# Making U two graphs ahead and spreading si by two DRAM transfers in place of TensorE transposes

**Profile.** One profiled execution on the slowest core, in us unless ns is written; L12 is line 12 of the kernel. 1 busy time (PEld: TensorE's weight loads), 2 busy tenths in 40 slices (PEclk: granted clock), 3 DMA queues, 4 the chain that ended last, 5 costly groups with the idle time before them and its releaser, 6 DMA issues.

```text
span 410.5 us, 8132 instructions
## 1 busy us (share of the span) xinstructions
PE 397.5 (97%) x2529; PEld 356.2 (87%) x2529; DVE 335.8 (82%) x894; ACT 268.1 (65%) x553; POOL 306.2 (75%) x485
## 2 busy tenths in 40 slices
PE   8999999999999999999999999999999999999882
PEld 5788899999989999998999999899999989889772
DVE  4687888888888888888888888888888888887885
ACT  3667667766666776666677667667766767766541
POOL 1345788777888877788887778888777888885563
PEclk9999999999999999999999999999999999999998
DMA  6756344443344443334444333444433342110002
GB/s 186 143 88 119 83 89 93 98 95 66 91 91 83 98 103 87 73 86 92 82 101 103 81 74 87 95 80 104 100 87 70 89 92 54 52 53 26 28 26 77
DMA packets 149919, 35.13 MB, mean 86 GB/s; under 512 B 132211, under 2 KB 149620, under 8 KB 149878
## 3 DMA queue, kind: packets, MB, share of 16 engines
q1 hardware_dynamic: 149456, 34.36, 38.9%
q10 hardware_dynamic: 422, 0.27, 0.2%
HBM read 26.22 MB, written 8.39 MB: 84 GB/s over the span
## 4 chain that ended last, share of the span: by engine, by line
PE 86%; issue 4%; POOL 3%; POOLq 3%; ACT 2%; DVE 1%; DVEq 0%
PE vh_ps L888 29%; PE go_ps L888 29%; PE u_ps L888 11%; PE e_ps L888 10%; PE ta_ps L896 3%; PE u_ps L921 2%; POOLq L252 1%; POOLq L250 1%; POOL res L301 1%; POOL xw L285 1%; PE vh_ps L925 1%; PE go_ps L902 1%; ACT xw L385 0%; ACT x L442 0%; ACT z L377 0%
## 5 line engine op out<-in xcount | busy, mean ns | idle before, releaser
L424 ACT ACTIVATE xwx<-go_ps 128x256 f32<-128x256 f32 x60 | 23.1, 384 | 53.7 <-PE go_ps L888 53.6
L251 POOL TENSOR_TENSOR ln_rstd<-ln_var,minus_half 128x2 f32<-128x2 f32 x63 | 44.4, 704 | 9.2 <-issue 0.4
L244 POOL TENSOR_TENSOR v_lo<-v,v_hi 128x512 fp32r<-128x512 f32 x30 | 39.0, 1300 | 13.7 <-ACT v_hi L359 13.4
L591 DVE BATCH_NORM_STATS2 bn<-y 128x6 f32<-128x256 f32 x126 | 47.1, 416 | 1.0
L285 POOL TENSOR_TENSOR xw<-xw,bias 128x512 f32<-128x512 f32 x32 | 41.7, 1304 | 3.7 <-ACT xw L385 3.7
L888 PE MATMUL vh_ps<-w_lo,xt_hi 128*128 128x512 f32 x128 | 42.8, 415 | 0.3 <-DVE v L739 0.3
L244 POOL TENSOR_TENSOR xt_lo<-xt,xt_hi 128x512 fp32r<-128x512 f32 x30 | 39.1, 1305 | 4.8 <-ACT xt_hi L359 4.8
L244 POOL TENSOR_TENSOR at_lo<-at,at_hi 128x512 fp32r<-128x512 f32 x31 | 40.4, 1303 | 2.6 <-ACT at_hi L359 2.6
L668 DVE SCALAR_TENSOR_TENSOR e_ps<-e_ps,row_inv,xw 128x256 f32<-128x256 f32 x64 | 28.3, 488 | 15.9 <-PE e_ps L888 15.8
L248 POOL TENSOR_TENSOR ln_shift<-mv,minus_one 128x2 f32<-128x2 f32 x63 | 12.8, 203 | 37.2 <-DVE mv L594 37.2
L888 PE MATMUL vh_ps<-w_hi,xt_lo 128*128 128x512 f32 x128 | 39.9, 393 | 0.0
(11 more groups left out here) (141 smaller groups left out, 1219.0 us busy)
## 6 DMA issues: line engine op xcount, KB each, us to landing
x<-in_x SPq DMA_DIRECT2D x32, 256.0 KB, 2.6
adjs<-in_adj SPq DMA_DIRECT2D x128, 64.0 KB, 2.5
result<-res SPq DMA_DIRECT2D x31, 256.0 KB, 2.1
xs<-in_x SPq DMA_DIRECT2D x120, 64.0 KB, 2.5
wk<-in_L_gnn_Wk SPq DMA_DIRECT2D x3, 256.0 KB, 5.1
wcat<-in_L_gnn_W SPq DMA_DIRECT2D x1, 512.0 KB, 4.3
wv<-in_L_gnn_Wv ACTq DMA_DIRECT2D x1, 256.0 KB, 3.8
result<-res SPq DMA_DIRECT2D x2, 128.0 KB, 1.7
```

The lines of the kernel that those rows point to most:

```text
L244: nc.gpsimd.tensor_tensor(dst, src, hi.bitcast(f32), ALU.subtract).then_inc(finished, 1)
L251: nc.gpsimd.tensor_tensor(ln_rstd[:, layer], ln_var[:, layer], minus_half[:], ALU.pow)
L424: nc.scalar.activation(xwx[:, c % 2, b], go_bank(c)[:, b, D:2 * D], ACT.Copy)
L591: nc.vector.bn_stats(bn[:, b], y[:, b])
```

**Old kernel.**

| | before |
|---|---|
| median of 3 runs | 412.08 us (412.06 to 412.27) |
| the profiled execution: its time, its span | 412.25 us, 410.5 us |
| TensorE (PE) busy | 397.5 us, 97% |
| VectorE (DVE) busy | 335.8 us, 82% |
| GpSimd (POOL) busy | 306.2 us, 75% |
| ScalarE (ACT) busy | 268.1 us, 65% |
| granted TensorE clock, mean | 0.996 |
| DMA | 35.13 MB, 86 GB/s |
| one U product (12 matmuls) | about 1.45 us |

**Task.**

```python
Xw = X @ Wv + bv
sj = Xw @ aw[:d, 0]
si = Xw @ aw[d:, 0]
e = leaky_relu(sj[:, None, :] + si[:, :, None] + ab[0], 0.2)
alpha = A * exp(e)
T = alpha / (sum(alpha, -1, keepdims=True) + 1e-12)
H = X @ W0 + (T @ X) @ W1 + (T @ T @ X) @ W2 + the three biases
x1 = layernorm(X + relu(H))
agg = (A @ x1) / max(sum(A, -1, keepdims=True), 1e-6)
out = layernorm(x1 + relu(concat(x1, agg) @ W.T))
```

**Modification.** U is made for graph k+2 in step k from step 5 on; the high and low parts of X and U have three buffers in place of two, the scores two. Step 5 makes two U's. For graphs 7 to 31, the SyncE queue stores si (128 partitions x 2 numbers) to a DRAM scratch and reads it back to every partition as `si_all`; Prelu reads that from SBUF. Exp of these graphs waits for the low part of the next U, since it writes over `u_ps`. Graphs 0 to 6 keep the transposes.

```diff
@@ -21,6 +21,9 @@
     STEADY = 3
     TAIL = GRAPHS - 3
 
+    SWITCH = STEADY + 2
+    BY_DMA = SWITCH + 2
+
     x_rows = x_in.rearrange("g (b p) d -> g p b d", p=P)
     out_rows = out.rearrange("g (b p) d -> g p b d", p=P)
 
...
@@ -60,10 +66,10 @@
         adjs = sb("adjs", [P, 2, NB, N // TILE, TILE])
         xt = sb("xt", [P, 2, DB, N])
         at = sb("at", [P, 4, NB, N])
-        xt_hi, xt_lo = sb("xt_hi", [P, 2, DB, N], f32r), sb("xt_lo", [P, 2, DB, N], f32r)
+        xt_hi, xt_lo = sb("xt_hi", [P, 3, DB, N], f32r), sb("xt_lo", [P, 3, DB, N], f32r)
         at_hi, at_lo = sb("at_hi", [P, 2, NB, N], f32r), sb("at_lo", [P, 2, NB, N], f32r)
 
-        u_hi, u_lo = sb("u_hi", [P, 2, NB, D + ONES], f32r), sb("u_lo", [P, 2, NB, D + ONES], f32r)
+        u_hi, u_lo = sb("u_hi", [P, 3, NB, D + ONES], f32r), sb("u_lo", [P, 3, NB, D + ONES], f32r)
         g_hi, g_lo = sb("g_hi", [P, NB, D + ONES], f32r), sb("g_lo", [P, NB, D + ONES], f32r)
         z = sb("z", [P, NB, N])
         et = sb("et", [P, 2, NB, N])
@@ -76,7 +82,9 @@
         x1t_hi, x1t_lo = sb("x1t_hi", [P, DB, N], f32r), sb("x1t_lo", [P, DB, N], f32r)
         xwx = sb("xwx", [P, 2, NB, D])
         res = sb("res", [P, 2, NB, D])
-        scores = sb("scores", [P, NB, COLS])
+        scores = sb("scores", [P, 2, COLS, NB])
+        si_all = sb("si_all", [P, 2, P, NB])
+        si_rows = nc.dram_tensor("si_rows", [2, P, NB], f32).ap()
         row_inv, deg_inv = sb("row_inv", [P, NB]), sb("deg_inv", [P, NB])
         bn1, bn2 = sb("bn1", [P, NB, 6]), sb("bn2", [P, NB, 6])
         mv1, mv2 = sb("mv1", [P, NB, 2]), sb("mv2", [P, NB, 2])
...
@@ -181,11 +191,26 @@
                     sp.wait_ge(g_res, done(c))
                     sp.dma_start(out_rows[c], res[:, c % 2]).then_inc(s_res[c % 2], 16)
 
+            def store_si(c):
+                if BY_DMA <= c < GRAPHS:
+                    sp.wait_ge(a_scores, done(c))
+                    sp.dma_start(si_rows[c % 2], scores[:, c % 2, SI]).then_inc(s_si_out[c % 2], 16)
+
+            def spread_si(c):
+                if BY_DMA <= c < GRAPHS:
+                    sp.wait_ge(s_si_out[c % 2], si_landed(c))
+                    sp.dma_start(si_all[:, c % 2], si_rows[c % 2:c % 2 + 1].broadcast_to([P, P, NB])
+                                 ).then_inc(s_si_in[c % 2], 16)
+
             def iteration(k):
                 load_x(k + 1)
+                store_si(k + 2)
                 load_adj_tiles(k + 4)
                 store(k - 3)
-                load_x_tiles(k + 5)
+                spread_si(k + 2)
+                if k == STEADY:
+                    load_x_tiles(k + 5)
+                load_x_tiles(k + 6)
 
             def load_wk(i):
                 sp.dma_start(wk[:, i], wk_in[i].rearrange("(b p) d -> p b d", p=P)).then_inc(s_wk[i], 16)
...
@@ -308,7 +333,10 @@
                 normalise_second(k - 3)
                 low_v(k)
                 add_bias(k)
-                low_xt(k + 2)
+                if k < SWITCH:
+                    low_xt(k + 2)
+                if k >= SWITCH - 1:
+                    low_xt(k + 3)
                 low_at(k)
 
             gp.wait_ge(s_bk, 16)
...
@@ -372,11 +399,18 @@
             def exponentials(c):
 
                 if here(c):
-                    act.wait_ge(p_si, done(c))
+                    if c < BY_DMA:
+                        act.wait_ge(p_si, done(c))
+                        si = si_ps
+                    else:
+                        act.wait_ge(s_si_in[c % 2], si_landed(c))
+                        si = si_all[:, c % 2].rearrange("p q b -> p b q")
                     for jb in range(NB):
-                        nc.scalar.activation(z[:, jb].rearrange("p (b q) -> p b q", q=P), si_ps, ACT.Prelu,
-                                             bias=scores[:, jb, SJ:SJ + 1], alpha=SLOPE).then_inc(a_z, 1)
+                        nc.scalar.activation(z[:, jb].rearrange("p (b q) -> p b q", q=P), si, ACT.Prelu,
+                                             bias=scores[:, c % 2, SJ, jb:jb + 1], alpha=SLOPE).then_inc(a_z, 1)
                     act.wait_ge(a_z, done_block(c, NB - 1))
+                    if c >= BY_DMA:
+                        act.wait_ge(v_u, done(min(c + 1, LAST)))
                     nc.scalar.activation(w_ps, z[:], ACT.Exp).then_inc(a_exp, 1)
 
             def copy_xw(c):
@@ -388,7 +422,7 @@
 
                 if here(c):
                     act.wait_ge(p_u, done(c))
-                    nc.scalar.activation(scores[:], u_ps[:, :, D:D + COLS], ACT.Identity,
+                    nc.scalar.activation(scores[:, c % 2].rearrange("p c b -> p b c"), u_ps[:, :, D:D + COLS], ACT.Identity,
                                          bias=score_half[:]).then_inc(a_scores, 1)
 
             def high_e(c):
@@ -405,9 +439,9 @@
             def high_xt(c):
                 if here(c):
                     act.wait_ge(v_xt, done_tiled(c))
-                    if here(c - 2):
-                        act.wait_ge(p_vh, done(c - 2))
-                    high(xt_hi[:, c % 2], xt[:, c % 2], a_xt)
+                    if here(c - 3):
+                        act.wait_ge(p_vh, done(c - 3))
+                    high(xt_hi[:, c % 3], xt[:, c % 2], a_xt)
 
             def high_at(c):
                 if here(c):
...
@@ -459,11 +493,21 @@
                 high_e(k)
                 copy_xw(k)
                 high_g(k - 2, 0)
-                score_sums(k + 1)
-                high_u(k + 1)
+                if k <= SWITCH:
+                    score_sums(k + 1)
+                    high_u(k + 1)
+                else:
+                    score_sums(k + 2)
+                    high_u(k + 2)
                 high_g(k - 2, 1)
+                if k == SWITCH:
+                    score_sums(k + 2)
+                    high_u(k + 2)
                 normalise_first(k - 1)
-                high_xt(k + 2)
+                if k < SWITCH:
+                    high_xt(k + 2)
+                if k >= SWITCH - 1:
+                    high_xt(k + 3)
                 high_v(k)
                 high_x1(k - 1)
 
@@ -522,19 +566,16 @@
             exponentials(LAST - 2)
             high_e(LAST - 2)
             copy_xw(LAST - 2)
-            score_sums(LAST - 1)
+            score_sums(LAST)
             high_g(LAST - 4, 0)
-            high_u(LAST - 1)
+            high_u(LAST)
             high_g(LAST - 4, 1)
             normalise_first(LAST - 3)
-            high_xt(LAST)
             exponentials(LAST - 1)
             high_v(LAST - 2)
             high_x1(LAST - 3)
             high_e(LAST - 1)
             copy_xw(LAST - 1)
-            score_sums(LAST)
-            high_u(LAST)
             high_at(LAST - 2)
             high_g(LAST - 3, 0)
             high_g(LAST - 3, 1)
@@ -722,7 +763,7 @@
             def low_u(c):
                 if here(c):
                     dve.wait_ge(a_u, done(c))
-                    low(u_lo[:, c % 2, :, 0:D], u_ps[:, :, 0:D], u_hi[:, c % 2, :, 0:D], v_u)
+                    low(u_lo[:, c % 3, :, 0:D], u_ps[:, :, 0:D], u_hi[:, c % 3, :, 0:D], v_u)
 
             def row_inverse(c):
                 if here(c):
@@ -752,11 +793,18 @@
                 first_statistics(k - 1)
                 low_g(k - 2, 0)
                 transpose_adj(k + 2)
-                low_u(k + 1)
+                if k <= SWITCH:
+                    low_u(k + 1)
+                else:
+                    low_u(k + 2)
                 low_g(k - 2, 1)
+                if k == SWITCH:
+                    low_u(k + 2)
                 row_inverse(k)
                 inner_hop(k)
-                transpose_x(k + 3)
+                if k == STEADY:
+                    transpose_x(k + 3)
+                transpose_x(k + 4)
 
             score_columns()
             low_first_xt(0)
...
@@ -907,18 +954,23 @@
                         pe.wait_ge(v_first, done(c))
                     else:
                         pe.wait_ge(g_xt, done_tiled(c))
-                    if here(c - 1):
-                        pe.wait_ge(v_e, done(c - 1))
+                    if c < BY_DMA:
+                        if here(c - 1):
+                            pe.wait_ge(v_e, done(c - 1))
+                    elif c == BY_DMA:
+                        pe.wait_ge(v_u, done(c - 1))
+                    else:
+                        pe.wait_ge(v_e, done(c - 2))
                     for b in range(NB):
-                        last = product(u_ps[:, b, 0:D + COLS], (xt_hi[:, c % 2], xt_lo[:, c % 2]), (w2_hi, w2_lo), b)
+                        last = product(u_ps[:, b, 0:D + COLS], (xt_hi[:, c % 3], xt_lo[:, c % 3]), (w2_hi, w2_lo), b)
                     last.then_inc(p_u, 1)
 
             def broadcast_si(c):
-                if here(c):
+                if c < BY_DMA:
                     pe.wait_ge(a_scores, done(c))
-                    pe.wait_ge(v_u, done(c))
+                    pe.wait_ge(v_u, done(c if c < BY_DMA - 1 else c + 1))
                     for b in range(NB):
```

(36 more changed lines are left out.)

**Predicted.** The prediction took TensorE's own stream as the bound: from about 412.1 us, 3.3 us gained by removing si transposes, against about 1 us lost once at the switch, for 409.8 us, range 407.0 to 411.9.

**After the run.** Change in run time: +1.7%.

The kernel became slower: 419.85 us median (418.54 to 420.05, 4 runs) against 412.17 us for the kernel before, a ratio of 1.0174 with a 95% interval of 1.0148 to 1.0200.

What follows compares the result with a forecast made beforehand.

Steps and rivals of the forecast that it cites:

- TensorE bounds the kernel in the steady stretch: Where the change acts, TensorE is busy for all 120 us of a 120 us stretch, at full clock, without a wait.
- the si transposes occupy 0.23 us of a step: Between the et-by-u product and the next, 0.71 us less two pairs' 0.48; full gain over 25 graphs 5.8 us.
- Only 0.13 us of that is gained: Each steady step's joint goes from 0.71 to 0.58 us, as in the tail, since the transposes also cover g_lo's hand-over.
- 24 x 0.13 us and 0.23 us for the last graph: Total gain on TensorE of 3.3 us; the last graph's transposes stand elsewhere, so count their full 0.23 us.
- The transfers are asked for a whole step early: si transfers, asked for a whole step before use: no wait expected; their extra issues fit a queue that has gaps.
- The switch at graph 5: TensorE waits about 1 us once, as ScalarE and VectorE split the second U first; that U's 1.45 us returns in the tail.
- The way it could end slower: Exposed joint or late si data costs 0.3 us a step, more than the 0.23 saved: 414.8 us; chance of slower 0.08.

**Why the prediction was wrong.**

The prediction forecast a gain, 412.1 to 409.8 us. The kernel took 419.85 us against 412.17. The main cause is one that the prediction did not have: making U two graphs ahead also moves VectorE's transposes of x one graph further ahead, and they run into a buffer of `xt` (the transposed x) that GpSimd has not finished with. In step 3 (the step that makes vh of graph 3) the second transpose waits 3.96 us for GpSimd's low part of graph 5, in step 4 the transpose of graph 8 waits 5.20 us for that of graph 6. TensorE stands still for 2.69 and 3.01 us behind them. With a third buffer of `xt` and nothing else changed the kernel took 411.71 us, 0.17% under the kernel before (0.9983, interval 0.9972 to 0.9994). With U two graphs ahead and the transposes of si kept on TensorE for all graphs, two buffers took 423.87 us and three 414.71 us on one chip: 9.2 us for the same cause, 8.0 us of it seen in the traces of steps 4 and 5.

Point by point:

- **TensorE bounds the kernel in the steady stretch, and the si transposes occupy 0.23 us of a step.** The stretch is still full, 120.00 of 120 us busy, so the bound held.
- **Only 0.13 us of that is gained, since VectorE's low part of g (g_lo) is late for the product that follows.** Right in size. From the last pair of the et-by-u product to the second pair of the next product it took 0.58 us as forecast, where it was 0.71 us. The reason fits but is less plain than it was told. Where g_lo had been done for 1.6 us, in step 5, the two pairs took 0.48 us; where it had been done for only 0.16 us, in a steady step, 0.58 us. But in the kernel before, the pair with g_lo already took 0.33 us in place of 0.24, behind the transposes, which held the stream for only 0.14 us. So most of what they were thought to cover was there with them too, and no run tried g_lo earlier.
- **24 x 0.13 us and 0.23 us for the last graph make 3.3 us.** Too much. With three xt buffers, steady steps took 12.03 us with the transposes and 11.90 us with the transfers, the 0.13 us. Against the kernel before, a steady step gained only 0.10 us (12.00 to 11.90), because with U two graphs ahead and the transposes kept a step took 12.03 us. Where those 0.03 us come from was not tried. And the pairs of the last two graphs stand in the tail, where their absence gained nothing: 55.79 us from the start of step 29 without them, 55.46 us with them, and TensorE's wait for x1 in step 29 grew from 0.15 to 0.27 us. In all, spreading si by DRAM was worth 3.0 us (414.71 against 411.71 us, both with three xt buffers), 2.6 us by the traces.
- **The transfers are asked for a whole step early and cost no wait.** Right. Storing si took 4.1 us from issue to landing and reading it back 4.0 us, in a step of 11.9 us, and no wait of ScalarE on either shows. On the Trainium skill's page "DMA: Bandwidth & Descriptors", section "Anatomy of one DMA — SWDGE (gpsimd) path", a transfer that GpSimd issues has a fixed cost of about 2.0 us, mostly the receipt of its write, heaviest where the target is HBM. These transfers are SyncE's. Only 1.0 KB goes out in the store, so most of its 4.1 us is not data; it is longer than the page's figure, and what part waited behind other transfers no run here separates.
- **The switch at graph 5 costs about 1 us, once, beside a second U that the tail pays back.** As to the step with the second U, step 5, the size was right: with three xt buffers step 5 took 14.36 us, 0.90 more than a step of 12.01 and a U of 1.45, of which 0.46 us is seen as TensorE's wait for x1. The tail of the changed kernel, from the start of step 29, paid back 1.0 us (55.86 against 56.85 us), not the 1.45 of the U. But the step of the prediction that failed is here: it took the second U for the whole cost of the switch, and put the wait on the xt buffer at nothing. The catch-up begins two steps earlier, in x: an additional transpose on VectorE, and an additional high and low part on ScalarE and GpSimd. The diff gave a third buffer to xt_hi, xt_lo and U, and none to xt; the wait that guards xt was in the code beside it, and I checked none of that for steps 3 and 4. The missing term was 7.9 us by the ratios (1.0174 - 0.9983 = 0.0191, of 412.3 us); in the traces, steps 4 and 5 took 34.39 us together with two xt buffers and 26.38 us with three.
- **TensorE's clock.** The prediction had no term for it. The granted clock was still full (1.00) through the second idle time of 3.01 us and fell to half just after TensorE had started again at 77.02: it was 0.50, that is 1.2 GHz in place of 2.4, from 77.3 to 80.7 us. It was 0.57 on average between 77 and 81 us, and the three pairs of go matmuls there and the U pair behind them start about 0.85 and 0.43 us apart where 0.47 and 0.24 are usual. From the first go matmul to the end of the same go and U work are 4.47 us there against 2.94 us after the first idle time of 2.69 us, which left the clock at full: 1.5 us more. With the transposes kept the same came again: full after 2.68 us idle, half for a time after 3.04 us. The Trainium skill, "TensorE: Matmul & The Clock Gate", section "What's actually happening", has the clock at either 1.2 or 2.4 GHz by how busy the engine has been; the rows agree, as the distance of matmuls doubles, about.
- **The way it could end slower** was given as a dearer passage from the et-by-u product to the next, or late si data. Neither happened.
- **Without the missing term** the rest can be seen by itself: the changed kernel with a third xt buffer took 411.71 us, 1.9 above the 409.8 that were forecast. Against the kernel before, its trace has 2.4 us more in step 5, 2.3 less over 23 steady steps and 1.1 less in the tail. That is a net gain of 1.0 us where the prediction had 2.3; 1.0 us more up to the start of step 3 takes it back in that execution.

In sum, the profiled spans went from 410.5 to 418.3 us: 0.6 us by the start of step 3, +3.3 in step 4, +7.1 in step 5 (1.45 of U, 3.01 of wait, 1.5 of slow clock, 0.90 of the switch itself, the rest small), -2.3 over 23 steady steps, -1.0 in the tail, which makes one U and two pairs of transposes less. Together, within rounding, the 7.8. The 0.6 us at the start varied between kernels (0.4 to 1.0 us in the three that were tried) and was not traced to anything.

**What to carry to other kernels.**

When a stage is moved one item further ahead, list every buffer along its whole chain, from load to last reader, and ask of each who frees it and where in that engine's order; one buffer left at the old depth is enough to bring a wait. Look at the steps in which the pipeline changes depth by themselves: an average over the run and a full steady stretch hide them, and a gain of 0.1 us a step needs tens of steps to pay for one wait of 3 us. And when an instruction is taken away, ask how much of the time around it stays: of the 0.23 us that two transposes seemed to occupy, 0.13 us were gained, since the pair of matmuls behind them takes longer than usual with them or without.

**What the runs showed of the hardware.**

TensorE idle for 2.69 us kept its full clock. After 3.01 us idle it started again at full clock at 77.02, and was granted half from 77.3 to 80.7 us, at a cost of about 1.5 us; so a wait can cost half as much again as it lasts. A store of 1 KB to DRAM took as long from issue to landing, 4.1 us, as the 128 KB read that followed it, 4.0 us.
